# Category rows gathered ahead, the degree loop written out, and first one-hots and last square sums made on ScalarE

## The diff under test

The plan asks for fewer row sets, in other superblocks, and the rounds of the degree stage are no longer a loop of two superblocks. The row indices of all of these superblocks are loaded once, and GpSimd asks for the rows of a superblock during the one before. Outside the nine superblocks of the graph rounds, ScalarE makes chunk 0 of each category, as relu(1 - |x|) in two passes. ScalarE also copies the last numerator, and sums the last squares by its accumulating output in place of one wide square and a reduction on VectorE. The slots of some steps are moved.

```diff
-    plan += [(RS_DEG // 2, [dict(cats=(0, 1, 2), graph=(0, 0), project=True), dict(cats=(0, 1), graph=(0, 1), project=True)])]
-    plan += [(1, [dict(cats=(0, 1, 2), graph=(0, RS_DEG - 1), close=0)])]
-    plan += [(1, [dict(cats=(0, 1), nodes=0)])]
-    plan += [(1, [dict(flags=True)]), (1, [dict()]), (1, [dict(scale=True)]), (1, [dict()]), (3, [dict(), dict()])]
-    plan += [(1, [dict(cats=(0, 1, 2), active=True)]), (1, [dict(cats=(0, 1))])]
+    for r in range(RS_DEG - 1):
+        plan += [(1, [dict(cats=(0, 1) if r % 2 else (0, 1, 2), graph=(0, r), project=r)])]
+    plan += [(1, [dict(cats=(0, 1), graph=(0, RS_DEG - 1), close=0)])]
+    plan += [(1, [dict(cats=(2,), nodes=0)])]
+    plan += [(1, [dict(cats=(0, 1), flags=True)]), (1, [dict()]), (1, [dict(scale=True)])] + [(1, [dict()])] * 7
+    plan += [(1, [dict(active=True)]), (1, [dict(cats=(0, 1))])]
     for n in range(1, LAYERS + 1):
-        for r in range(RS2):
-            plan += [(1, [dict(cats=(0,), graph=(n, r), **(dict(close=n) if r == RS2 - 1 else {}))])]
-        plan += [(1, [dict(cats=(0, 1, 2), nodes=n)])]
+        for r, cats in enumerate((((2,) if n == 1 else ()), (), (0,))):
+            plan += [(1, [dict(cats=cats, graph=(n, r), **(dict(close=n) if r == RS2 - 1 else {}))])]
+        plan += [(1, [dict(cats=(1, 2), nodes=n)])]
         if n < LAYERS:
-            plan += [(1, [dict(cats=(0, 1))])]
+            plan += [(1, [dict(cats=(0,))])]
...
-AT_PE = dict(variance=(8, 13), feature=(19, 26), product=(21, 28))
-AT_ACT = dict(lo=(0, 1), square=(3, 4), rstd=(9, 14), relu=(12, 17), feature=(20, 27), zsquare=(24, 31))
-AT_DVE = dict(parts=(10, 12), normalise=(21, 26), bias=(32, 39), zvariance=(41, 46))
+AT_PE = dict(variance=(11, 16), feature=(21, 28), product=(24, 31))
+AT_ACT = dict(lo=(0, 1), square=(3, 4), rstd=(12, 17), relu=(15, 20), feature=(22, 29), zsquare=(27, 34))
+AT_DVE = dict(parts=(10, 12), normalise=(24, 29), bias=(35, 42))
...
+            sp.dma_start(slot_c[:, :, :, :], cate_tiles[0:NSLOT, :, :].rearrange("s p (c t) -> p s c t", c=CATE)[:, :, CATE - len(CATS):CATE, :]).then_inc(s_slots, 16)
...
-            def rows_of(g, used, q, u):
-                pool.wait_ge(t_ci[q], (u + (1 if q else 0)) * 16)
-                pool.wait_ge(t_rowsfree[g], used + PRIME)
-                pool.sem_inc(s_own["pool"], 1)
-                for t in range(TILES):
-                    gather(rowsT[g][:, t, :], T16_d[g], slot_c[q][:, LOADED.index(CATS[g]), t:t + 1], t_rows[g])
+            def rows_of(i):
+                for g in (gathering().get(i, ()) if i not in asked else ()):
+                    pool.wait_ge(t_rowsfree[g], sum(g in c for k, c in gathering().items() if k < i) + PRIME)
+                    for t in range(TILES):
+                        gather(rowsT[g][:, t, :], T16_d[g], slot_c[:, i, LOADED.index(CATS[g]), t:t + 1], t_rows[g])
+                asked.add(i)
...
+                if isinstance(i, int):
+                    rows_of(i + 1)
                 if active:
                     pool.wait_ge(s_nr2, 1)
                     registers["more"] = pool.value_load(nround2[0:1, 1:2], min_val=0, max_val=ROUNDS_MAX - RS2)
+                    rows_of(i + 2)
                     pool.wait_ge(s_act, 1)
...
-                        pe.wait_ge(t_oh, i * NKT + (kt + 1))
+                        if j == 0:
+                            pe.wait_ge(t_ohf, i * CATE + (kt // KT + 1))
+                        else:
+                            pe.wait_ge(t_oh, i * NOH + (kt - kt // KT))
...
             def last_square(i, b):
                 act.wait_ge(t_zb, i * NB + (b + 1 + PRIME))
-                act.wait_ge(t_red, i * NB + PRIME)
-                A(ZQ[b][:, :, :], ZB[b][:, :, 0:D], ACT.Square).then_inc(t_zq, 1)
+                act.wait_ge(t_zq, i * NB + PRIME)
+                A(num3[:, ds(i * TILES + b * TB, TB)], ZB[b][:, :, D], ACT.Copy)
+                for t in range(TB):
+                    last = A(ZQ[b][:, t, :], ZB[b][:, t, 0:D], ACT.Square, accum_out=var3[:, ds(i * TILES + (b * TB + t), 1)])
+                last.then_inc(t_zq, 1)
...
+            def distance(i, q, c, k):
...
+                A(dist[k % 2][:, :], cate_b[q][:, c, :], ACT.Abs).then_inc(t_dist, 1)
+            def first_chunk(i, cats, k):
...
+                A(onehot[0], dist[k % 2][:, :], ACT.Relu, scale=-1.0, bias=one[:, :]).then_inc(t_ohf, 1 + len(cats) if last else 1)
...
-            def last_numerator(i, b):
-                dve.wait_ge(t_zb, i * NB + (b + 1 + PRIME))
-                V.tensor_copy(num3[:, ds(i * TILES + b * TB, TB)], ZB[b][:, :, D])
-            def last_variance(i, b):
-                dve.wait_ge(t_zq, i * NB + (b + 1 + PRIME))
-                V.tensor_reduce(var3[:, ds(i * TILES + b * TB, TB)], ZQ[b][:, :, :], AX.X, ALU.add).then_inc(t_red, 1)
...
-                    if kt is not None:
+                    if kt is not None and (jj or not distances(graph)):
...
-                        V.tensor_scalar(onehot[kt % RING], cate_b[q][:, c, :], float(P * jj), None,
-                                        ALU.is_equal).then_inc(t_oh, 1 if kt < count - 1 else 1 + skipped(cats))
+                        made = V.tensor_scalar(onehot[kt % RING], cate_b[q][:, c, :], float(P * jj), None, ALU.is_equal)
```

More of the change, by code:

```diff
@@ L61 @@
 NKT = CATE * KT
+NOH = NKT - CATE
+OH_LEAD = (9, 6)
 RING = 10
@@ L95, in superblocks, with gathering, by_vector @@
     return plan
+def gathering():
+    cats, i = {}, 0
+    for n, sbs in superblocks():
+        for p in sbs:
+            if p.get("cats"):
+                assert n == 1
+                cats[i] = p["cats"]
+            i += 1
+        i += (n - 1) * len(sbs)
+    return cats
+NSLOT = 1 + max(gathering())
+def by_vector():
+    found, i = set(), 0
+    for n, sbs in superblocks():
+        for p in sbs:
+            if p.get("graph") and p["graph"][0]:
+                found.add(i)
+            i += 1
+        i += (n - 1) * len(sbs)
+    return found
 XROWS = 6 * CONT
 XPARTS = ((0, 0), (0, 1), (0, 2), (1, 0), (1, 1), (2, 0))
-AT_PE = dict(variance=(8, 13), feature=(19, 26), product=(21, 28))
-AT_ACT = dict(lo=(0, 1), square=(3, 4), rstd=(9, 14), relu=(12, 17), feature=(20, 27), zsquare=(24, 31))
-AT_DVE = dict(parts=(10, 12), normalise=(21, 26), bias=(32, 39), zvariance=(41, 46))
+AT_PE = dict(variance=(11, 16), feature=(21, 28), product=(24, 31))
+AT_ACT = dict(lo=(0, 1), square=(3, 4), rstd=(12, 17), relu=(15, 20), feature=(22, 29), zsquare=(27, 34))
+AT_DVE = dict(parts=(10, 12), normalise=(24, 29), bias=(35, 42))
 AT_CATS = (24, 40, 46)
@@ L223, in rec_kernel @@
         zero_l = sb("zero_l", [P, P], f16)
-        slot_c = [sb(f"slot_cate{q}", [P, len(CATS), TILES], i32) for q in range(2)]
+        slot_c = sb("slot_cate", [P, NSLOT, len(CATS), TILES], i32)
         ident16 = sb("ident16", [P, P], f16)
@@ L239, in rec_kernel @@
         dlast = sb("dlast", [P, 1])
-        ys = sb("ys", [P, COLS])
-        yd = sb("yd", [P, COLS])
+        ys, yd = (keys[:, a, :, :].rearrange("p h c -> p (h c)") for a in range(2))
         bstat = sb("bstat", [P, 4, CONT])
@@ L287, in rec_kernel @@
         var3 = sb("var3", [P, COLS])
+        dist = [sb(f"dist{k}", [P, SB], f16) for k in range(2)]
+        one = sb("one", [P, 1])
         num3 = sb("num3", [P, COLS])
@@ L333, in rec_kernel @@
         t_cx = [sem(f"t_cx_loaded{q}") for q in range(2)]
-        t_ci = [sem(f"t_cate_tiles_loaded{q}") for q in range(2)]
+        s_slots = sem("cate_tiles_loaded")
         t_rows = [sem(f"t_T_rows_gathered{g}") for g in range(len(CATS))]
@@ L338, in rec_kernel @@
         t_cm = sem("t_cate_shifted")
-        t_oh, t_ohfree = sem("t_onehot_ready"), sem("t_onehot_free")
+        t_oh, t_ohf, t_dist, t_ohfree = sem("t_onehot_ready"), sem("t_first_onehot_ready"), sem("t_distance_ready"), sem("t_onehot_free")
         t_A, t_Afree = sem("t_A_done"), sem("t_A_evacuated")
@@ L344, in rec_kernel @@
         t_xn, t_R = sem("t_xn_ready"), sem("t_R_ready")
-        t_Z, t_zb, t_zq, t_red = sem("t_Z_done"), sem("t_zb_ready"), sem("t_zq_ready"), sem("t_zq_reduced")
+        t_Z, t_zb, t_zq = sem("t_Z_done"), sem("t_zb_ready"), sem("t_z_taken")
         s_fin, s_fs, s_y, s_out = sem("fin_var"), sem("fin_rstd"), sem("y_ready"), sem("y_stored")
-        primed = [*t_rowsfree, *s_nfree, s_xev, t_x, t_V, t_ln, t_sd, t_xn, t_Z, t_zb, t_zq, t_red, t_Cfree, t_R, s_ext]
+        primed = [*t_rowsfree, *s_nfree, s_xev, t_x, t_V, t_ln, t_sd, t_xn, t_Z, t_zb, t_zq, t_Cfree, t_R, s_ext]
         BACK = TOP + PRIME
@@ L373, in run @@
                         at["graph"] = (n, 2 * it + r)
-                    if at.pop("project", False):
-                        at["project"] = (it, k)
                     close = at.pop("close", None)
@@ L405, in node_step, with distances @@
         def node_step(project, s):
-            it, k = project
-            m = len(AT_NODES) * k + s
-            return m % 2, it * len(AT_NODES) + m // 2
```

(118 more changed lines are left out.)

## What the kernel has to compute

```python
deg = segment_sum(ones(E), dst, N); dis = where(deg > 0, rsqrt(max(deg, 1)), 0)
for _ in range(3):                                    # three graph layers
    x = segment_sum(x[src] * (dis[src] * dis[dst])[:, None], dst, N)
    out = out + x / 4
ce = cate_table[cate_features.T] * (cf != 0)[..., None]
cate_emb = layer_norm(ce.reshape(E, 5 * 64) @ Wc + bc, ln1_g, ln1_b)
cont_emb = layer_norm(batch_norm(cont_features.T) @ Wq + bq, ln2_g, ln2_b)
seq = layer_norm(relu(concat(cate_emb, cont_emb)) @ Wm + bm, ln3_g, ln3_b)
return concat(out[src], out[dst], seq) @ Wf + bf      # one number per edge
```

## The kernel as it stood

| | |
|---|---|
| median of three runs | 3882.45 us (3878.04 to 3892.55) |
| the profiled execution: its time, its span | 3890.55 us, 3887.8 us |
| TensorE busy | 3355.1 us (86%) |
| VectorE busy | 3330.1 us (86%) |
| ScalarE busy | 1289.9 us (33%) |
| GpSimd busy | 2905.3 us (75%) |
| chain of waits | GpSimd 61%, issue 18%, TensorE 12% |

### Profiler output for the unedited kernel

One profiled execution on the slowest core, in us unless ns is written; L12 is line 12 of the kernel. 1 busy time (PEld: TensorE's weight loads), 2 busy tenths in 40 slices (PEclk: granted clock), 3 DMA queues, 4 the chain that ended last, 5 costly groups with the idle time before them and its releaser, 6 DMA issues.

```text
span 3887.8 us, 63259 instructions
## 1 busy us (share of the span) xinstructions
PE 3355.1 (86%) x15858; PEld 1659.8 (43%) x15858; DVE 3330.1 (86%) x8018; ACT 1289.9 (33%) x2367; POOL 2905.3 (75%) x2109
## 2 busy tenths in 40 slices
PE   1388888994777859899999999999999999999997
PEld 0154443441443434444444444444444444444443
DVE  3788789994665746899999999999999999999997
ACT  2022223331444536333333333333333333333333
POOL 0087778777877778688888877787778778777877
PEclk9978889996888979999999999999999999999998
DMA  2244432122122222222222222222222222221221
GB/s 107 101 103 104 99 90 55 44 57 49 39 53 51 39 50 55 56 57 49 51 57 46 54 56 45 55 56 46 55 55 45 56 55 45 56 55 46 56 54 28
DMA packets 133462, 226.63 MB, mean 58 GB/s; under 512 B 98867, under 2 KB 104931, under 8 KB 116972
## 3 DMA queue, kind: packets, MB, share of 16 engines
q1 hardware_dynamic: 50895, 185.60, 14.1%
q0 software_dynamic: 74672, 22.79, 8.3%
q10 hardware_dynamic: 7780, 17.00, 1.7%
HBM read 209.90 MB, written 13.04 MB: 57 GB/s over the span
## 4 chain that ended last, share of the span: by engine, by line
POOL 61%; issue 18%; PE 12%; DMA 4%; DVE 3%; another core or an unknown queue 1%; ACT 1%; POOLq 0%; DVEq 0%; ACTq 0%; SPq 0%
POOL ys L518 35%; POOL sqj L518 6%; POOL gdst L518 6%; POOL yd_d L628 5%; PE bank L777 5%; POOL wide L518 4%; POOL gath L518 3%; PE bank L709 2%; POOL nodemem L518 2%; PE bank L724 1%; PE bank L754 1%; DMA cxp_d<-wide 1%; DMA gath<-u_d,listmem 1%; PE bank L712 1%
## 5 line engine op out<-in xcount | busy, mean ns | idle before, releaser
L777 PE MATMUL bank<-wide,T 125*128 125x500 f16 x11360 | 2642.6, 380 | 79.8 <-DVE wide L1434 79.1
L1434 DVE TENSOR_SCALAR wide<-wide 125x1000 f16<-125x1000 f16 x5680 | 2364.2, 471 | 134.8 <-PE bank L777 119.9
L777 PEld LDWEIGHTS bank<-wide,T 125*128 125x128 f16 x11360 | 1094.1, 100 | 1446.3 <-issue 213.5
L518 POOL DMA_INDIRECT ys<-out_d,ends x1000 | 1388.7, 1389 | 355.5 <-issue 355.5
L518 POOL DMA_INDIRECT wide<-T_d,slot_cate x376 | 507.8, 1351 | 257.2 <-issue 212.2
L857 ACT ACTIVATE wide<-bank,sc_i 64x500 f32<-64x500 f32 x250 | 157.3, 671 | 952.1 <-PE bank L777 950.5
L754 PE MATMUL bank<-SQ,blockones 128*128 128x500 f32 x500 | 289.4, 663 | 117.5 <-ACT SQ L863 115.5
L863 ACT ACTIVATE SQ<-X 128x500 f32<-128x500 f32 x250 | 153.9, 619 | 490.9 <-DVE X L1374 490.8
L876 ACT ACTIVATE wide<-wide,b,g 128x500 f32<-128x500 f32 x250 | 200.7, 803 | 342.6 <-DVE wide L1383 342.2
L518 POOL DMA_INDIRECT sqj<-dis_d,listmem x160 | 244.0, 1525 | 66.9 <-issue 64.3
L760 PEld LDWEIGHTS bank<-wm,wide 128*125 128x125 f32 x2000 | 268.1, 196 | 40.4 <-ACT wide L876 3.6
(11 more groups left out here) (218 smaller groups left out, 1842.6 us busy)
## 6 DMA issues: line engine op xcount, KB each, us to landing
wide<-cate_d SPq DMA_DIRECT2D x125, 1220.7 KB
ys<-out_d,ends POOLq DMA_INDIRECT x1000, 3.0
nodemem<-in_node ACTq DMA_DIRECT2D x50, 312.5 KB, 3.6
wide<-cxp_d SPq DMA_DIRECT2D x750, 15.6 KB
wide<-T_d,slot_cate POOLq DMA_INDIRECT x376
cxp_d<-wide SPq DMA_DIRECT2D x3, 1953.1 KB
wide<-in_cont SPq DMA_DIRECT2D x1, 3906.2 KB
u_d<-nodemem POOLq DMA_DIRECT2D x3, 976.6 KB, 6.5
```

Source lines behind the costliest of these rows:

```text
L518: G.indirect_dma_start(out=out, out_offset=None, in_=table, in_offset=bass.IndirectOffsetOnAxis(index, 0)).then_inc(done, 16)
L777: ins = mm(psA[q][b][:, 0:BLK], lhsT=T16[:, j, c, :], rhs=onehot[kt % RING][:, b * BLK:(b + 1) * BLK], start=kt == 0, stop=kt == count - 1 ...
L1434: V.tensor_scalar(onehot[kt % RING], cate_b[q][:, c, :], float(P * jj), None, ALU.is_equal).then_inc(t_oh, 1 if kt < count - 1 else 1 + sk ...
```

## Expected

GpSimd's unbroken gathers after the store of out_d were taken to bound the kernel, if the superblock loop keeps up. Layers 110, active edges 20, degree stage 10 and queue end 5 made 145 us: 3738 us, within 3660 to 3830.

## On the chip

Run time went down by 4.4%.

The changed kernel takes 3713.15 us (median of four runs, 3710.26 to 3716.37). The kernel before, on the same chip, takes 3885.49 us, here also as the median of four runs. The ratio is 0.9557, with a 95% interval from 0.9536 to 0.9578, so 172 us are gone. The profiled execution took 3716.37 us, with a span of 3714.5 us.

The account below looks back on a forecast made before the run.

Parts of the forecast that it names:

- The end moves as far as `out_d` is stored earlier, if the loop keeps up.: Whole kernel: GpSimd's gathers behind the store of out_d stay 2304 us, so an earlier store, near 1430 us, moves the end.
- The layers: Graph layers ahead of out_d: 80 gathers per layer in place of 112 save 35 to 40 us each, 110 in all.
- some time off for the products that TensorE makes in place of the gathered rows: In the layers: each dropped row set adds 20 matmuls of 0.22 us, putting a layer near 165 us of TensorE.
- The choice of the active edges: Stage ahead of the first layer: it loses 16 gathers, about 20 us.
- The degree stage: Early stage ahead of out_d: fewer row gathers save perhaps 10 us.
- The loop keeps up: Superblock loop beside GpSimd's last queue: VectorE is relieved, TensorE limits at about 25 us a superblock, before 26.5.
- The way to a slower kernel: Superblock loop: ScalarE holds TensorE at first chunks, 28.5 us a superblock, end near 3935 us; slower by over 0.5%: 0.09.
- The estimate of 1.1 us for a pass of 1000 columns: Superblock loop: ScalarE gains ten such passes per superblock, 1.1 us each, and stays below TensorE.
- GpSimd's last queue: Gathers after the store of out_d: 2304 us left alone, except perhaps 5 us saved as the last run beside idle engines.

## Looking back

### Why the prediction was right, and which of its terms were off

The main cause of the measured outcome is that GpSimd has 104 fewer row gathers (13 sets of eight) to issue ahead of the store of `out_d`, and so begins its last, unbroken queue of gathers 151 us sooner. Of the 173 us that the profiled span lost, that is 151 us. Put back into the changed kernel, 80 of these gathers in the layers cost 130.5 us, and 24 in the superblock that chooses the active edges 37.7 us. ScalarE's part is worth 28 us more, mostly because without it the superblock loop would have ended last.

In what follows, the gathers' part is the new plan with fewer row sets, the early asking for rows and the degree loop written out; ScalarE's part is the first one-hots, the last square sums and the moved step slots. Each was also measured alone. Two more kernels are the changed one with 80 row gathers back in the layers, in the node steps asked for behind the table store (sets back, layers), and with 24 back in the superblock that chooses the active edges (sets back, choice). The marks of the traces, in us:

| | before | changed | gathers' part alone | ScalarE's part alone | sets back, layers | sets back, choice |
|---|---|---|---|---|---|---|
| `dis_d` stored | 601.1 | 604.1 | 584.0 | 601.9 | 599.7 | 601.2 |
| first layer table stored | 913.1 | 903.3 | 900.9 | 900.1 | 900.4 | 900.8 |
| first gather of the layers | 988.8 | 948.6 | 946.3 | 971.3 | 945.8 | 983.4 |
| `out_d` stored | 1569.5 | 1418.3 | 1408.9 | 1562.1 | 1538.2 | 1447.8 |
| last gather begins | 3871.9 | 3698.7 | 3700.0 | 3845.4 | 3824.9 | 3732.8 |
| span | 3887.8 | 3714.5 | 3735.4 | 3861.4 | 3840.9 | 3749.0 |

Forecast were 145 us: 140 from an earlier store of `out_d` and 5 from GpSimd's queue behind it. The profiled span lost 173 us: 151 and 22. The 151 are 10 up to the store of the first layer table, 30 from there to the first gather of the layers, and 111 in the layers.

**The end moves as far as `out_d` is stored earlier, if the loop keeps up.** This was the frame of the prediction, and it held. With ScalarE's part alone the loop was as short as in the changed kernel, and the time was 3857 us, 29 us less than before. With the gathers' part alone it was 3741 us, 145 us less. The shorter loop is not the main cause.

**The layers: 110 us forecast, 111 us measured** (from 580.7 to 469.8 us between their first gather and the store of `out_d`). One layer was forecast near 165 us; from the second table store to the third it took 168 us (1094.0 to 1262.3), before 209. With ten row sets put back in the layers, and the rows still asked for one superblock ahead, this stretch took 592 us and the kernel 3843.7 us. So the number of gathers is the cause, and not the early asking. Before the change the layers waited for gathers, of rows and of the graph (waits from 900 to 1600 us of the kernel before: us in total, times, longest):

```profile
ACT oh_lo L897 <- DMA gath<-u_d,listmem: 79.4, 15, 10.1
...
PE bank L733 <- DMA wide<-T_d,slot_cate: 54.3, 7, 12.7
```

The forecast took some time off for the products that TensorE makes in place of the gathered rows. The windows of the layers, before and then after, show how that was paid:

```profile
990.00:1570.00 580.00, 449.75 (x2038) 239.39 (x2038) 355.50 (x823) 288.99 (x772) 446.11 (x326) 0.87 0.23 47
```

```profile
950.00:1420.00 470.00, 450.12 (x2142) 237.99 (x2141) 377.60 (x844) 338.94 (x1025) 333.11 (x237) 0.96 0.25 54
```

TensorE ran more instructions (2142 against 2038) in the same 450 us of busy time. Its mean granted clock, which lies between the two levels of 1.2 and 2.4 GHz, rose from 0.87 to 0.96 of the higher one, and the same 576 graph products took 146.4 us in place of 154.2. What fell is its idle time in the layers, from 130 to 20 us, and that is nearly the whole gain there. It is now busy for 96% of the layers, and GpSimd, busy for 333 us, no longer sets their pace.

**The choice of the active edges: 20 us forecast, about 30 us measured** (75.7 to 45.3 us between the first table store and the first gather of the layers). The term, 16 gathers, was right in number (40 stood there, 24 remain) and too small in price: among the 40 four took 2.2 to 3.6 us. With three sets put back into that superblock, 24 gathers, the stretch grew again by 37.3 us and the kernel by 37.7 us.

**The degree stage: perhaps 10 us forecast, nothing gained.** This is the step that failed. The store of `dis_d` came at 604.1 us in place of 601.1, and at 599.7 and 601.2 us in the two other kernels with the same stage. The gathers' part alone did bring 17 us here (601.1 to 584.0). ScalarE's part took them back. ScalarE also issues the loads of the node embeddings, in order with its other work, and TensorE then waited for them. The waits of TensorE from 172 to 584 us, before, after, and with the gathers' part alone (us in total, times, longest):

```profile
PE bank L724 <- DMA nodemem<-in_node: 0.9, 2, 0.7
```

```profile
PE bank L751 <- DMA nodemem<-in_node: 41.8, 10, 5.3
```

```profile
PE bank L745 <- DMA nodemem<-in_node: 6.5, 5, 2.3
```

The expected gain turned into a new wait, one for each of the ten degree rounds that load nodes. That this wait is what took the 17 us is read from the traces; no run took it away by itself. It cost little in the end: the stage behind it, from the store of `dis_d` to the first table, took 317 us with the gathers' part alone and 299 us in the changed kernel. The first tables are stored within 2.4 us of each other (900.9 and 903.3). That the first table still came 10 us earlier than before, as the sum has it, is luck: the time came from the stage of the flag gathers, which the prediction did not name.

**The loop keeps up: 25 us a superblock forecast, 25.4 us measured, limited by TensorE**, as forecast. ScalarE stays below it, 395 of 500 us busy. The way to a slower kernel that the prediction named, ScalarE holding TensorE at each first chunk, did not come: in 500 us TensorE had no idle time ahead of its one-hot products. The estimate of 1.1 us for a pass of 1000 columns measured 1025 ns without a bias tile and 1124 ns with one. The Trainium skill, "ScalarE: Activation LUTs", section "What ACT_TABLE_LOAD costs", gives about 186 ns and 0.833 ns per column for a pass with immediate operands, and about 280 ns with a bias taken from a tile. By it the two passes are an estimate of 1019 and 1113 ns; the trace agrees.

Two passes of ScalarE, 2.15 us, replace one of VectorE of 0.43 us (384.4 us for 888 one-hots). It pays, since ScalarE was 33% busy and the loop waited for VectorE: from 2500 to 3000 us of the kernel before, TensorE's idle 16.9 us are waits for a square that ScalarE makes, and that square waited for VectorE.

```profile
L754 PE MATMUL bank<-SQ,blockones 128*128 128x500 f32 x76 | 39.9, 607 | 16.9 <-ACT SQ L863 16.9
...
L863 ACT ACTIVATE SQ<-X 128x500 f32<-128x500 f32 x38 | 23.6, 620 | 67.0 <-DVE X L1374 67.0
```

The page "ScalarE: Activation LUTs" of the Trainium skill, "Rules for kernel authors", puts a relu on VectorE, as the faster engine. Per pass the trace agrees; for the loop it came out the other way.

The loop matters more than the prediction made of it. At 26.5 us a superblock it would have ended last: with the gathers' part alone it was 35.4 us from the start of the last gather to the end, against 15.8 us.

**GpSimd's last queue: "left alone", 5 us forecast, 22 us measured** (2302 to 2280 us from the store of `out_d` to the start of the last gather). The term was too small. The changed loop ends near 3620 us, and the last gathers, about 80 us, run beside idle engines. There a gather takes 1.49 us (47 in the 70 us from 3620 us), against 1.73 us in the steady stretch (289 in 500 us); over 80 us that is about 13 us. The step from the store of `out_d` to the first gather from it took 5 us in place of 11. With the gathers' part alone, where the loop runs to the end, the last 40 gathers took 75 us, before 72, in the changed kernel 59. VectorE's lower load is not what did it: with the gathers' part alone VectorE was as busy as before (483 of 500 us), and GpSimd issued 290 gathers in the same 500 us.

**What stays open.** The stage of the 160 flag gathers, from the store of `dis_d` to the first table, took 312 us before and 317 us with the gathers' part alone, but 298 to 301 us in all four kernels with ScalarE's part. It is not that a shorter loop leaves GpSimd alone for longer at the end of this stage: the last 40 of the gathers took 66 us before and in the changed kernel. The difference lies in those that run beside the loop; whether VectorE's lower load there is the reason, no run shows. Issuing the node loads earlier was not tried.

### What to carry to other kernels

Where one engine has an unbroken queue to the end, look for what stands ahead of that queue in the same engine: each row gather taken away there was worth about 1.6 us (130 us for 80 gathers), though TensorE had to do the work instead. Then see what ends last once the queue is shorter; here a second change, worth less than 1% by itself, kept the loop from taking part of the gain back. And when work moves to an engine with room, look at what else that engine issues: here TensorE waited 41.8 us for loads behind the new passes, before 0.9 us.

### What the runs showed of the hardware

More instructions cost TensorE no more busy time in the layers (450 us with 2038 and with 2142 records), where it waited less and its mean granted clock was 0.96 in place of 0.87. The same 576 graph products took 376 ns each at 0.96, 392 ns at 0.87, and 399 ns with ten row sets back, where the clock was 0.86 and the busy time 450 us too.

A gather takes longer beside VectorE's pass of 5,000 columns. A pair from the kernel before (start us, us):

```profile
2659.38 1.51 DVE L1370 TENSOR_SCALAR wide<-wide,pidx 125x5000 f16<-125x5000 f16 x1
2659.48 2.48 POOL L518 DMA_INDIRECT ys<-out_d,ends  x1 [0.30 <-issue]
```

Of the 2080 indirect DMAs of the kernel before, 161 took over 1.8 us, and 111 of these ran beside one of the 125 such passes; in the changed kernel it is 122 of 152.

An accumulating square on ScalarE shows as two records, the pass and a read of the accumulator, here for 64 columns from 2500 to 3000 us of the changed kernel:

```profile
L913 ACT ACTIVATE ZQ<-ZB 125x64 f32<-125x64 f32 x152 | 36.3, 239 | 0.0
...
L913 ACT ACTIVATION_READ_ACCUMULATOR ZQ<-ZB x152 | 28.3, 186 | 0.0
```

The two overlap: in the timeline such pairs begin 0.24 us apart, so four of them take about 1 us, against 0.42 us for one square over all 256 columns and another 0.40 us of reduction on VectorE.
